# A graph layer's first message pass: segment marks by position, softmax weights in PSUM, 128-row gathers, and node rows kept in SBUF

**Profile.** One profiled execution on the slowest core, in us unless ns is written; L12 is line 12 of the kernel. 1 busy time (PEld: TensorE's weight loads), 2 busy tenths in 40 slices (PEclk: granted clock), 3 DMA queues, 4 the chain that ended last, 5 costly groups with the idle time before them and its releaser, 6 DMA issues. The chain is left out here.

```text
span 2574.7 us, 30295 instructions
## 1 busy us (share of the span) xinstructions
PE 1408.0 (55%) x6534; PEld 1142.1 (44%) x6535; DVE 1049.7 (41%) x2083; ACT 460.2 (18%) x1262; POOL 1246.6 (48%) x1282
## 2 busy tenths in 40 slices
PE   0503444444443113567997899601655565657877
PEld 0303333333332012457997799501443444445556
DVE  4604333333333177733334444542232333346543
ACT  0103323323332001123444333100000000002210
POOL 1357777777774670002330333363777777711320
PEclk8756666767666556557999899755787777769988
DMA  2125666666665400232224333452333333310001
GB/s 98 56 44 167 213 222 221 225 219 222 222 224 170 127 19 13 78 106 84 72 71 128 113 107 108 115 119 93 104 106 104 106 104 106 104 29 1 0 0 50
DMA packets 190807, 287.65 MB, mean 112 GB/s; under 512 B 38599, under 2 KB 153346, under 8 KB 190664
## 3 DMA queue, kind: packets, MB, share of 16 engines
q0 software_dynamic: 58736, 134.19, 18.6%
q1 hardware_dynamic: 122076, 145.80, 17.3%
q10 hardware_dynamic: 9950, 7.12, 1.0%
HBM read 199.04 MB, written 87.82 MB: 111 GB/s over the span
## 5 line engine op out<-in xcount | busy, mean ns | idle before, releaser
L558 POOL DMA_INDIRECT gat_rows<-xh_tab,gat_ix x378 | 439.6, 1163 | 133.3 <-issue 111.9
L792 PE MATMUL bank<-sum_rows,sum_hot 128*125 x896 | 294.2, 493 | 317.1 <-SPq L766 274.0
L775 POOL DMA_INDIRECT sum_rows<-xn_tab,src_e x392 | 370.6, 945 | 168.4 <-issue 116.0
L792 PEld LDWEIGHTS bank<-sum_rows,sum_hot 128*125 128x125 f32 x896 | 212.6, 248 | 398.8 <-issue 357.5
L626 PE MATMUL bank<-gat_rows,gat_same 128*128 128x264 f32 x784 | 238.2, 475 | 87.4 <-DVE gat_rows L599 87.4
L626 PEld LDWEIGHTS bank<-gat_rows,gat_same 128*128 128x128 f32 x784 | 186.0, 242 | 135.4 <-issue 94.7
L813 DVE TENSOR_TENSOR sums<-sums,bank 125x256 f32 x224 | 94.0, 421 | 349.1 <-PE bank L792 338.9
L1440 POOL COPY e_ix<-slot_token 128x1 int32 x112 | 20.4, 183 | 379.2 <-PEq L1489 218.7
L646 ACT COPY gat_outs<-bank 128x264 f32<-128x264 f32 x392 | 148.3, 378 | 163.0 <-PE bank L626 145.6
L1635 DVE TENSOR_TENSOR e_h<-e_gated,bank 128x342 f32<-128x342 f32 (+1 forms) x112 | 57.1, 510 | 235.2 <-ACT e_gated L1585 235.2
L1443 POOL DMA_INDIRECT e_x<-xn_tab,e_ix x112 | 108.9, 972 | 88.4 <-POOL e_ix L1440 87.6
(11 more groups left out here) (422 smaller groups left out, 2936.0 us busy)
## 6 DMA issues: line engine op xcount, KB each, us to landing
parts<-gat_outs SPq DMA_DIRECT2D x28, 1904.0 KB, 8.1
gat_dstb<-dst_pad SPq DMA_DIRECT2D x28, 896.0 KB, 5.5
y_tab<-e_y SPq DMA_DIRECT2D x112, 128.0 KB, 2.5
w_raw<-in_L_ffn_w_dram SPq DMA_DIRECT2D x32, 256.0 KB
e_y<-y_tab SPq DMA_DIRECT2D x56, 128.0 KB, 2.0
sum_rows<-xn_tab,src_e POOLq DMA_INDIRECT x392, 2.7
gat_rows<-xh_tab,gat_ix POOLq DMA_INDIRECT x378, 3.9
xh_tab<-xh ACTq DMA_DIRECT2D x1, 3222.7 KB
```

The costliest lines, as they stand in the source:

```text
L558: pool.indirect_dma_start(out=rows[s][:, t, :], out_offset=None, in_=table, in_offset=bass.IndirectOffsetOnAxis(ap=ix[s][:, t:t + 1], axis ...
L775: pool.indirect_dma_start(out=rows[:, at // IP % (RING * GPAIRS), at % IP, :], out_offset=None, in_=k.xn_tab, in_offset=bass.IndirectOffse ...
L792: m = nc.tensor.matmul(k.ps[s][0:P, 0:C], hot[u][:, s, c, :], rows[:, bass.ds(slot, 1), c, :].rearrange("p a c -> p (a c)"), start=(c == 0 ...
```

**Starting point.**

- median of the timed runs: 2573.34 us (2569.43 to 2575.88)
- the profiled execution: its own time, its span: 2576.65 us, 2574.7 us
- busy: PE / PE weight loads: 1408.0 us / 1142.1 us
- busy: DVE / ACT / POOL: 1049.7 us / 460.2 us / 1246.6 us
- read from HBM, written: 199.04 MB, 87.82 MB
- broadcast target rows (`gat_dstb`): 28 loads of 896 KB, 5.5 us from issue to landing
- stores of the sums (`parts`): 28 stores of 1904 KB, 8.1 us to landing
- mean granted TensorE clock: 0.737 of full speed

**Reference program.**

```python
def _L0_gnn_ref(x, edge_index, W, att_src, att_dst, bias, gamma, beta):
    xh = (x @ W).reshape(N, H, D)                       # N = 3125, H = 8, D = 32
    a_src = jnp.einsum('nhd,hd->nh', xh, att_src)
    a_dst = jnp.einsum('nhd,hd->nh', xh, att_dst)
    src = jnp.concatenate([edge_index[0], loops])
    dst = jnp.concatenate([edge_index[1], loops])
    e = jax.nn.leaky_relu(a_src[src] + a_dst[dst], NEG_SLOPE)
    m = jax.ops.segment_max(e, dst, num_segments=N)
    e = jnp.exp(e - m[dst])
    denom = jax.ops.segment_sum(e, dst, num_segments=N)
    msg = xh[src] * (e / denom[dst])[:, :, None]
    out = jax.ops.segment_sum(msg, dst, num_segments=N).reshape(N, H * D) + bias
    ...
x = x + _L0_gnn_ref(_layernorm(x, axis=-1), ...)
x = x + _L0_ffn_ref(_layernorm(x, axis=-1)[None], ...)[0]
x = x + _L1_gnn_ref(_layernorm(x, axis=-1), ...)
x = x + _L1_ffn_ref(_layernorm(x, axis=-1)[None], ...)[0]
```

**Modification.**

- In the first pass each edge gets a seat, the place in its tile of its segment's last edge (one more scan, transpose and copy at the start). The marks compare that seat with the lane numbers 0 to 127, held in PSUM bank 0. The broadcast loads of target rows are gone.
- The weights are written by a second Exp into bank 0 as well, and the products with the rows read them there. Masks, logits, maxima and weights share the bank, and the masks are turned ahead of the logits.
- The gathers take their indices from `src_e` directly, and GpSimd's and SyncE's loops are unrolled.
- The gathers of node arrays (windows, main rows, chains, expert outputs) go to 128 partitions instead of 125, with zero indices for the last three.
- `res` is not stored to `x1_tab` before the experts and not loaded from it after them.
- Several short loops over node tiles are unrolled.

```diff
+    k.lane = k.sb("lane", [128, EP])
...
-    k.main_row = k.sb("main_row", [P, NT], I32)
-    k.chain_row = k.sb("chain_row", [P, NT], I32)
+    k.main_rows = k.sb("main_row", [128, NT], I32)
+    k.chain_rows = k.sb("chain_row", [128, NT], I32)
+    k.main_row, k.chain_row = k.main_rows[0:P, :], k.chain_rows[0:P, :]
...
+    k.seat_e = k.sb("seat_e", [EP, ET])
...
-    k.x1_tab, k.xn_tab, k.y_tab = k.dram("x1_tab", [N, C]), k.dram("xn_tab", [N, C]), k.dram("y_tab", [NI * M, C])
+    k.xn_tab, k.y_tab = k.dram("xn_tab", [N, C]), k.dram("y_tab", [NI * M, C])
...
+        seat, seat0, minus = sb("seat", [Q, J * EP]), sb("seat0", [Q, J * EP]), sb("minus", [Q, J * EP])
...
+            nc.gpsimd.iota(minus[:, :], pattern=[[0, J], [-1, EP]], base=0, channel_multiplier=0, allow_small_or_imprecise_dtypes=True).then_inc(placed, 1)
             nc.gpsimd.memset(k.ones[:, :], 1.0)
+            nc.gpsimd.iota(k.lane[:, :], pattern=[[1, EP]], base=0, channel_multiplier=0, allow_small_or_imprecise_dtypes=True)
+            for rows in (tiles_i[:, :], k.main_rows[:, :], k.chain_rows[:, :], k.places[:, :, :]):
+                nc.gpsimd.memset(rows, 0)
...
-                pool.indirect_dma_start(out=window[:, t, :], out_offset=None, in_=k.dst_pad.rearrange("(a b) -> a b", b=EP),
-                                        in_offset=bass.IndirectOffsetOnAxis(ap=tile_i[:, t:t + 1], axis=0)).then_inc(windows_in, 16)
+                pool.indirect_dma_start(out=windows[:, t, :], out_offset=None, in_=k.dst_pad.rearrange("(a b) -> a b", b=EP),
+                                        in_offset=bass.IndirectOffsetOnAxis(ap=tiles_i[:, t:t + 1], axis=0)).then_inc(windows_in, 16)
...
-            for b, t in enumerate((dstq, srcq, same, same)):
+            for b, t in enumerate((dstq, srcq, same, same, seat)):
...
-            me(dve, v.tensor_scalar(k.tile_dst[:, :], dstq[:, 0:J * EP:EP], float(N - 1), None, ALU.min))
+            v.tensor_scalar(k.tile_dst[:, :], dstq[:, 0:J * EP:EP], float(N - 1), None, ALU.min)
+            dve.wait_ge(placed, 1)
+            me(dve, v.scalar_tensor_tensor(out=seat0[:, :], in0=same[:, 1:J * EP + 1], scalar=-1.0, in1=minus[:, :], op0=ALU.add, op1=ALU.mult))
+            me(dve, v.tensor_tensor_scan(seat[:, ::-1], same[:, 1:J * EP + 1][:, ::-1], seat0[:, ::-1], 0.0, ALU.mult, ALU.add))
             v.tensor_scalar(same[:, :], same[:, :], -1.0, BIG, ALU.add, ALU.mult).then_inc(edges_f, 2)
-            for b, t in enumerate((k.dst_e, k.src_e, k.fwd_e, k.bwd_e)):
+            for b, t in enumerate((k.dst_e, k.src_e, k.fwd_e, k.bwd_e, k.seat_e)):
...
+        turned_logit, turned_mask = k.ps[0][0:SB * H, 0:EP], k.ps[0][0:SB * H, 0:2 * EP]
+        running, weight = k.ps[0][0:SB * H, EP:2 * EP], k.ps[0][:, EP:EP + SB * H]
+        turned_max, lane = k.ps[0][:, 2 * EP:2 * EP + SB * H], k.ps[0][:, 3 * EP:4 * EP]
...
         @block.sync
         def _(sp):
...
-            dst_rows = k.dst_pad.rearrange("(b e) -> b e", b=NB)
...
             sp.sem_inc(outs_free, 2)
-
-            def load(b, s, guarded=True):
-                if guarded:
-                    sp.wait_ge(same_made, b)
-                sp.dma_start(dstb[s][:, :], dst_rows[bass.ds(b, 1), :].to_broadcast([EP, SB * EP])).then_inc(dstb_in[s], 16)
-
...
+            for b in range(NB):
+                s = b % 2
                 sp.wait_ge(taken, b * SB + SB + BK)
...
-                    sp.wait_ge(maxima_in, b + 1)
-                sp.dma_start(out_rows[:, bass.ds(b, 1), :, :].rearrange("e b t c -> e (b t) c"), outs[s][:, :, :]).then_inc(outs_out[s], 16)
-                sp.wait_ge(outs_out[s], 16 * turn + 16)
+                sp.wait_ge(maxima_in, b + 1)
+                sp.dma_start(out_rows[b], outs[s][:, :, :]).then_inc(outs_out[s], 16)
+                sp.wait_ge(outs_out[s], 16 * (b // 2) + 16)
                 sp.sem_inc(outs_free, 1)
-
...
 
         @block.gpsimd
         def _(pool):
-            def gather(b, s):
-                pool.wait_ge(sums, b * SB + SB)
-                nc.gpsimd.tensor_copy(ix[s][:, :], k.src_e[:, bass.ds(b * SB, SB)]).then_inc(ix_made, 1)
-                pool.wait_ge(ix_made, b + 1 - here)
-                pool.sem_inc(issuing, 1)
+            for b in range(1, NB):
+                if b >= R:
+                    pool.wait_ge(sums, b * SB + SB)
                 for t in range(SB):
-                    pool.indirect_dma_start(out=rows[s][:, t, :], out_offset=None, in_=table,
-                                            in_offset=bass.IndirectOffsetOnAxis(ap=ix[s][:, t:t + 1], axis=0)).then_inc(rows_in[s], 16)
-
-            for s in range(here, R):
-                gather(s, s)
-            with pool.Fori(1, NB // R) as i:
-                for s in range(R):
-                    gather(i * R + s, s)
+                    pool.indirect_dma_start(out=rows[b % R][:, t, :], out_offset=None, in_=k.xh_tab,
+                                            in_offset=bass.IndirectOffsetOnAxis(ap=k.src_e[:, b * SB + t:b * SB + t + 1], axis=0)).then_inc(rows_in[b % R], 16)
 
         @block.vector
         def _(dve):
             v, me = nc.vector, st["dve"]
-            dve.sem_inc(same_made, 1)
+            me(dve, v.tensor_copy(lane, k.lane[:, :]))
             with dve.Fori(0, NB // R) as i:
...
 
         @block.tensor
         def _(pe):
...
             with pe.Fori(0, NB // R) as i:
                 for s in range(R):
                     b = i * R + s
-                    if weighted:
-                        pe.wait_ge(logits_made, b + 1)
-                        pe.wait_ge(weights_made, b + 1)
-                        nc.tensor.transpose(k.ps[0][0:SB * H, 0:EP], logit[:, :, :].rearrange("p t h -> p (t h)"), k.ident[:, :])
-                        for m in range(2):
-                            mm = nc.tensor.transpose(k.ps[0][0:SB * H, EP * (m + 1):EP * (m + 2)], mask8[:, m, :, :].rearrange("p t h -> p (t h)"), k.ident[:, :])
-                        mm.then_inc(logits_turned, 1)
-                        pe.wait_ge(maxima_made, b + 1)
-                        nc.tensor.transpose(k.ps[0][:, 384:384 + SB * H], maxima[:, :], k.ident[0:SB * H, 0:SB * H]).then_inc(maxima_turned, 1)
-                    pe.wait_ge(same_made, b + 2)
...
+                    pe.wait_ge(mask_made, b + 1)
+                    for m in range(2):
+                        mm = nc.tensor.transpose(turned_mask[:, EP * m:EP * (m + 1)], mask8[:, m, :, :].rearrange("p t h -> p (t h)"), k.ident[:, :])
+                    mm.then_inc(masks_turned, 1)
+                    pe.wait_ge(masks_in, b + 1)
+                    pe.wait_ge(logits_made, b + 1)
+                    nc.tensor.transpose(turned_logit, logit[:, :, :].rearrange("p t h -> p (t h)"), k.ident[:, :]).then_inc(logits_turned, 1)
+                    pe.wait_ge(maxima_made, b + 1)
+                    nc.tensor.transpose(turned_max, maxima[:, :], k.ident[0:SB * H, 0:SB * H]).then_inc(maxima_turned, 1)
+                    pe.wait_ge(same_made, b + 1)
                     for t in range(SB):
-                        if weighted and t % (SB // 2) == 0:
+                        if t % (SB // 2) == 0:
                             pe.wait_ge(messages, 2 * b + 1 + 2 * t // SB)
                         pe.wait_ge(taken, b * SB + t + 1)
                         nc.tensor.matmul(k.ps[1 + t % BK][:, 0:sums_w], same[s % 2][:, t, :], rows[s][:, t, 0:sums_w],
...
+                    act.wait_ge(masks_turned, b + 1)
+                    nc.scalar.copy(masks[:, :], turned_mask).then_inc(masks_in, 1)
                     act.wait_ge(outs_free, b + 1)
-                    if weighted:
-                        act.wait_ge(logits_turned, b + 1)
-                        nc.scalar.copy(masks[:, :], k.ps[0][0:SB * H, EP:3 * EP]).then_inc(masks_in, 1)
-                        act.wait_ge(maxima_turned, b + 1)
-                        nc.scalar.copy(outs[s % 2][:, :, C + H:RW], k.ps[0][:, 384:384 + SB * H].rearrange("p (t h) -> p t h", h=H)).then_inc(maxima_in, 1)
-                        act.wait_ge(less_max, b + 1)
-                        nc.scalar.activation(rows[s][:, :, C:C + H], shifted[:, :, :], ACT.Exp).then_inc(weights_made, 1)
+                    act.wait_ge(maxima_turned, b + 1)
+                    nc.scalar.copy(outs[s % 2][:, :, C + H:RW], turned_max.rearrange("p (t h) -> p t h", h=H)).then_inc(maxima_in, 1)
+                    act.wait_ge(less_max, b + 1)
+                    nc.scalar.activation(rows[s][:, :, C:C + H], shifted[:, :, :], ACT.Exp)
+                    nc.scalar.activation(weight, shifted[:, :, :].rearrange("p t h -> p (t h)"), ACT.Exp).then_inc(weights_made, 1)
...
-            gather_rows(pool, k.mains, k.parts[:, :], k.main_row, k.mains_in)
+            gather_rows(pool, k.mains_all, k.parts[:, :], k.main_rows, k.mains_in)
...
-            gather_rows(pool, chain, k.chains[:, :], k.chain_row, chains_in)
+            gather_rows(pool, chains, k.chains[:, :], k.chain_rows, chains_in)
...
```

(109 more changed lines are left out.)

171 lines of the change are left out of this document (67 added, 104 removed).

**Effect.** The kernel now needs 4.6% less time.

| | before | after |
|---|---|---|
| median, us | 2571.39 (2569.34 to 2575.88, four runs) | 2452.62 (2450.12 to 2458.51, four runs) |
| ratio | | 0.9539, 95% interval 0.9516 to 0.9562 |
| profiled span, us | 2574.7 | 2449.2 |

A forecast was written before the change was run, and what follows sets the result against it. The prediction took GpSimd's issue of row gathers to bound the first message pass. Sum: 2573 - 110 (first pass) - 9 (expert outputs) - 6 (chains) - 2 (reload, loops) + 3 (start) = 2449 us, range 2425 to 2490.

The forecast's parts named there:

- The bound and the first pass: First message pass: set by GpSimd issuing gathers; 378 at 1.24 us, 470 us instead of about 580, so 110 us less.
- a gather takes what it takes in the second pass: First pass: with one operand in PSUM, gathers take 945 ns, or 1.24 us each with the time between them.
- the issue stays the bound: First pass: a group of 14 gathers takes 17.4 us, no other engine is busy over 9.6 us of one.
- Drops 25 MB of broadcast loads: First pass: the change drops 25 MB of broadcast loads; no separate size was given.
- Drops the index copies with their waits: First pass: GpSimd's index copies and waits go, within the 110 us; copies took 5 us, time between gathers 133.3.
- The strongest way to slower: First pass: products stretch and steps sharing bank 0 serialise 28 groups at about 23 us, giving 2600 us; slower had chance 0.02.
- The expert outputs: Gathers of expert outputs: 50 with 128 rows instead of 125 give at most 14 us, of which 9 were counted.
- The limit by VectorE: Expert outputs' phase: VectorE limits part of it, so only 9 of at most 14 us were counted.
- The chains: Chain gathers: 25 with 128 rows instead of 125 give 6 us.
- The start: Start of the kernel: the new scan, transposes and copy cost 3 us.
- the loops and the reload: Unrolled loops and the node rows' dropped store and reload: together they give 2 us.

**Why the prediction came out where it did.**

The kernel went from 2571 to 2453 us against a forecast of 2449, with a range of 2425 to 2490. The main cause is shown: in the first message pass the time is set by GpSimd issuing 378 row gathers, and a gather that begins beside a large VectorE operation whose two inputs both lie in SBUF is held until that operation ends. With one input of the products and of the comparison in PSUM, the mean gather fell from 1163 to 946 ns; with both inputs put back into SBUF and nothing else undone it rose to 1132 ns and the kernel to 2522.4 us, 69.7 us of the 118.8 gained. With the weights alone in PSUM the kernel before took 2528.5 us, 42.9 less, so products and comparison share the effect.

The traces show how a gather is held. In the kernel before 82 of the 378 gathers took more than 1.05 us. Each began during a product or the comparison, and each ended 0.81 to 0.82 us after the end of that operation. Those that had already begun when the operation started kept 0.95 us. In the changed kernel none of the 378 took more than 1.05 us.

- **The bound and the first pass: forecast 110 us less, measured 105.4 us less.** The steps "a gather takes what it takes in the second pass" and "the issue stays the bound" held: 945 and 946 ns, 17.5 us a group of 14 (472.4 us from first to last gather, over 27 groups) against 17.4 forecast, and VectorE still waiting 201.6 us for rows. The gathers fell by 439.6 - 357.5 = 82.1 us. Of these, 70.5 came back with both inputs in SBUF. Most of the other 11.6 us lies in the comparison: the gathers held by it lost 28.6 us in the kernel before and 19.2 us with the inputs back, those held by the products 52.7 and 51.1. In the kernel before VectorE idled 57.0 us before its comparisons, 40.2 of them for the broadcast load, and a gather could begin soon after a comparison did. In the changed order the comparison follows the products at once (0.4 us idle in all), and every gather that it holds begins at least 1.17 us into it, as the products have just let the one before it go. No run changed this order alone.
- **"Drops 25 MB of broadcast loads" was no term of its own in the sum, rightly.** With these loads issued for nobody the kernel took 2447.4 us, at 262 GB/s in the pass instead of 213, and the gather stayed at 946 ns.
- **"Drops the index copies with their waits" had the right place for its share, but not the cause.** About 23 us of the pass's gain lay between the gathers (577.5 - 439.6 = 137.9 us before, 472.4 - 357.5 = 114.9 after), and with GpSimd's loop, copies and semaphore increments taken out of the kernel before, it took 2546.1 us, 25.4 less. In the trace of the kernel before, 26 gaps at the copies are 1.00 us where 0.30 is usual, 18 us, and four gaps of the loop are 1.56 us, 5 us. The copies with their waits are the small part: put back into the unrolled stream they cost 3.4 us (2456.0 us). The first gather then stood 0.27 us behind its copy, not 0.79. The 0.52 us between these, 13.5 us in 26 groups, go with a semaphore increment that the kernel before has between copy and gather; they are as large in its groups ahead of the loop. No run took that increment away alone.
- **The strongest way to slower, bank 0 serialising each group at 23 us, did not come.** The products took 2017 ns with an input in the bank (2025 before), and a group went at 17.5 us.
- **The expert outputs: forecast 9 us, too low.** The 50 gathers fell from 1233 to 967 ns and the combine stage from 127.6 to 116.4 us. With all 125-row gathers put back, the kernel took 2465.2 us, 12.6 more, and the combine stage 14.2 us longer. The limit by VectorE, for which the forecast took 5 us off, was not there: in the changed kernel VectorE still waited 19.8 us of that stage for gathered rows. Dropping the reload of the node rows gave nothing that shows: with 125 rows and no reload that stage took 130.6 us, with 125 rows and the reload, before the change, 127.6.
- **The chains: forecast 6 us, measured 2 to 3.** The 25 gathers fell from 1201 to 947 ns, but the stage of chains and nodes only from 200.7 to 198.6 us. GpSimd's wait at the barrier before them grew from 13.1 to 17.0 us, and its wait for VectorE behind them from 8.9 to 16.6 us: most of the time moved into waits.
- **The start: forecast 3 us more, measured 3.3 less; the loops and the reload: forecast 2 us less, measured more.** The router's stage, with its loop unrolled and the store of the node rows dropped, became 4.0 us shorter, and is 97.2 to 97.6 us in all five kernels with these changes, 101.5 to 101.6 in the three without; no run parts the two. The part behind the second pass became 7.0 us shorter, of which only some 2 to 3 are clear of the variation: two kernels with the old code there took 288.0 and 287.7 us, the five with the new code 284.6 to 285.9. Against that the experts' stage, whose code is unchanged, took 7.5 us more; it took 528.8 to 531.3 us in these five kernels and 519.6 to 525.2 in the three others. Its cause stays open.

So the sum was nearly met by its one large term; the small ones were wrong by 2 to 9 us each, and that they cancelled is luck.

The Trainium skill, "SBUF — State Buffer", section "Who interferes with whom", states that VectorE with two SBUF inputs contends with a GpSimd instruction that reads SBUF, since the second input comes through a read interface that both share, and that with one SBUF input (outside the two-port modes) it does not. This case's traces agree: 1132 against 946 ns by the place of one input. The same section infers that a `tensor_tensor` leaves the generation of DMA descriptors on GpSimd alone; for these gathers, whose indices lie in SBUF, the measurement says otherwise (1.63 to 1.74 us beside such an operation against 0.95), and it decides.

**What to carry to other kernels.**

Where GpSimd's gathers set the pace, put one input of each large two-input VectorE operation that runs beside them into PSUM. Here it took no time on VectorE (2017 against 2025 ns) and 0.2 us off the mean gather, for a second Exp of 28 x 0.25 us on ScalarE, which was not the bound. If an operation must keep both inputs in SBUF, let it follow another such operation at once: by the two traces, the gathers lost 0.7 us to each comparison that did and 1.0 to each that stood alone. Compare the mean of the same instruction in two stages of the profile before blaming traffic; a load put back for nobody tells the two apart in one run. Gather 128 rows rather than 125, and look at the gaps at copies, semaphore increments and loop turns, but count a gain only in stages where GpSimd is waited for.

**What the runs showed of the hardware that was not expected.**

- A gather that begins beside a VectorE operation of 2.0 us with both inputs in SBUF ended 0.81 to 0.82 us after that operation's end, in 82 of 82 cases in the kernel before. With the weights alone in PSUM, one gather that started 0.16 us after a comparison of 2.02 us lasted 2.68 us, 1.73 more than the usual 0.95.
- A gather of 125 rows took 1201 to 1251 ns on average and made 74 more packets than one of 128 rows at 946 to 991 ns. The Trainium skill, "DMA: Bandwidth & Descriptors", section "Why a DMA increments its semaphore by 16 and not by 1", says that a transfer is spread over the largest number of engines, up to 16, that divides the slowest dimension of both its sides, with an exception on trn2 for some direct copies that GpSimd issues; no run here shows over how many engines a gather went.
- 49 GB/s more DMA traffic (262 against 213), at a DMA share of 0.81, did not move a gather's 946 ns.
- A gather stood 0.79 us behind the copy of its indices with a semaphore increment between them, inside a loop and ahead of it, and 0.27 us without the increment. That the increment is the cause is read from the traces; no run isolated it.
